# Two neighbouring tiles of conv layers one to three as one unit of five products

## The chip, the cores and the metric

The kernel runs on one core of one Trainium2 chip. The metric is the device time of one execution in microseconds (us). TensorE does the matmuls (here called products), VectorE and ScalarE elementwise work, GpSimd small powers and gathers; each engine works through its own queue in order, and the engines meet at semaphores. Results of TensorE land in PSUM, which this kernel cuts into 8 banks of 512 fp32 columns.

## The reference, cut to what matters

64 audio samples of 20000 values go through seven convolutions, each followed by a layernorm over the 128 channels and a GELU:

```python
for w, g, b, s in zip(conv_ws, ln_gs, ln_bs, strides):   # taps 10,3,3,3,3,2,2; strides 5,2,2,2,2,2,2
    h = conv1d(h, w, s)
    h = layernorm_over_channels(h, g, b)
    h = gelu(h)
out = layernorm(h) @ proj_w + proj_b                     # 62 tokens of 192 per sample
h = out + attention(layernorm(out))                      # linear attention, no softmax
h = h + experts(layernorm(h))                            # two routers, 4 + 4 experts
```

Layer 1's output at position p is w0 x[2p] + w1 x[2p+1] + w2 x[2p+2], a 128 x 128 weight for each tap; layers 2 to 4 have the same form.

## The kernel before

Samples are taken in pairs: 32 bodies, one per pair, of which 30 are a loop. Positions are spread over residue tiles: layer 0 leaves 16 tiles of 500 columns (2 samples x 250), tile r holding the positions r, r+16, ...; layer 1 has 8 such tiles, layer 2 four, layer 3 two, layers 4 to 7 one each (7 stands for the final layernorm, a product with the identity). A tile (layer, t) is a *slot*; a body has 18 slots in the order of the table `SLOTS`. So slot (1, t) reads layer 0's tiles 2t, 2t+1 and 2t+2, and its neighbour (1, t+1) reads 2t+2, 2t+3 and 2t+4: the middle one twice.

One slot goes round the engines thus. TensorE sums one product for each tap in a bank of `ps_y` (the bank is k % 2 for slot k; line 1123; `taps` issues all but the last, `conv` the last). ScalarE squares the bank into `sq` (549) and copies it into `ycp` (551). TensorE averages the squares over channels into `ps_v` (`colsum`, 1137). After every sixth slot VectorE makes 1/sqrt for the six (`newton`: `statistics`, thirteen operations in a chain, from line 736). Eight slots later (`LAG`) TensorE spreads the slot's values over 128 rows into the one bank `ps_r` (`bcast`, 1148), VectorE multiplies `ycp` by it (`normalise`, 759), and ScalarE applies scale, shift and GELU (`finish`, 561). (The weights are centred beforehand, so there is no mean to subtract.)

Between the slots stand other steps, put there by the table `EXTRA`, which is written by hand: `zmm`, `psum` and `pbc` make the input sums and the normalisation of the next pair (VectorE: 654 to 664 and 679); `l0` is a group of four layer-0 products into four banks (1086) whose four GELUs (542) ScalarE applies where `l0_gelu` stands; `att` is one of nine attention steps (TensorE in `ps_a`, 1158 and following; layernorms on VectorE from 698). The slots of one body belong to several pairs, upper layers to earlier ones: a pair comes out of attention `DEPTH` = 5 bodies after it began. All engines walk the same list, from `order()`, and each picks the steps that concern it, so the list sets the order of every queue. Layer 0's banks are `ps_a` and the three of `ps_l`; a group waits until attention has left `ps_a`, and attention after it until the first GELU of the group has read it.

After the last body an ending (`finish_order`) brings the slots and attention passes that are left to their end, and then follow routing, the experts and the stores, on other lines. The DMA queue of SP loads the pairs and writes the results.

The lines the steps turn on, of TensorE:

```python
pe.wait_ge(stat_seq, (i * NB + batch + 1) * STEPS)   # bcast: the statistics of its six slots
pe.wait_ge(norm_done, i * NS + k + YCOPIES)          # bcast: ps_r read by the normalise before
pe.wait_ge(sq_done, i * NS + k + 1)                  # colsum: the square
pe.wait_ge(l0_gelu, evicted)                         # attention: ps_a read by a layer-0 GELU
```

## Time and profile before

| | us |
|---|---|
| median of 3 runs | 3061.35 (3060.84 to 3062.22) |
| the profiled execution, its own time | 3063.12 |
| its span | 3061.3 |
| TensorE busy with matmuls / weight loads | 2741.0 (90%) / 1536.7 (50%) |
| VectorE busy | 1312.3 (43%) |
| ScalarE busy | 1453.0 (47%) |
| GpSimd busy | 181.0 (6%) |

The mean granted TensorE clock of the core is 0.946 of full speed. The shares are averages over parts with different limits: the loop of bodies takes about 2300 us from the first tenth of the run, then come the ending, routing and the experts. A matmul of fp32 is two records in the trace, so two products stand as "x4". In a row of the order of time, the brackets at the end give how long the engine had been idle before, and which engine's tile ended that.

### The profile page before, as it was taken

The page shows a single profiled execution, that of the slowest core. Times are in us where ns is not written, and L with a number is a line of the kernel's source. Part 1 is how long each engine was busy: PE and PEld are TensorE (multiplying, and loading weights), DVE is VectorE, ACT ScalarE, POOL GpSimd, SP SyncE. Part 2 cuts the span into 40 slices and gives each one's busy share as a digit, 9 for nine tenths or more (in the row PEclk, how much of TensorE's full clock was granted, in tenths as well). Part 3 has the DMA queues.
Part 4 walks back from the last instruction along what each step waited for, and adds up shares of the span by engine and source line. Part 5 has one row for each costly group of instructions (what it writes and reads, how often), then busy time and mean ns, then how long its engine had stood idle before and what let it go on. Part 6 is the DMA issues. An engine that isn't in the chain of part 4 may idle for free.

```text
span 3061.3 us, 51156 instructions
## 1 busy us (share of the span) xinstructions
PE 2741.0 (90%) x16516; PEld 1536.7 (50%) x16517; DVE 1312.3 (43%) x3802; ACT 1453.0 (47%) x2667; POOL 181.0 (6%) x216
## 2 busy tenths in 40 slices
PE   4999999999999999999999999999999863599970
PEld 2444444444444444444444444444444432589970
DVE  2444444444444444444444444444444444463341
ACT  1455555555555555555555555555555320123320
POOL 1000000000000000000000000000000000303412
PEclk8999999999999999999999999999999865699995
DMA  4000000000000000000000000000000003212212
GB/s 124 5 5 6 6 5 4 4 4 4 4 4 4 4 4 4 4 4 4 4 4 4 4 4 4 4 5 6 6 0 1 1 0 110 81 37 79 81 45 67
DMA packets 59427, 57.63 MB, mean 19 GB/s; under 512 B 12504, under 2 KB 55352, under 8 KB 59264
## 3 DMA queue, kind: packets, MB, share of 16 engines
q1 hardware_dynamic: 53248, 44.59, 5.3%
q0 software_dynamic: 6144, 12.59, 1.4%
q8 instruction: 20, 0.33, 0.0%
q14 instruction: 15, 0.12, 0.0%
HBM read 35.61 MB, written 21.53 MB: 19 GB/s over the span
## 4 chain that ended last, share of the span: by engine, by line
issue 83%; PE 10%; POOL 2%; DVE 1%; SPq 1%; DMA 1%; POOLq 0%; DVEq 0%; ACT 0%
PE ps_r L1271 2%; PE ps_l L1271 2%; PE ps_l L1261 1%; PE ps_l L1262 1%; PE ps_y L1261 1%; PE ps_y L1262 1%; POOL pool L514 1%; POOL trs L486 1%; SPq L424 0%; DMA pool<-in_w 0%; PE ps_a L1235 0%; SPq L425 0%; PE ps_v L1251 0%; POOL pool L475 0%; PE ps_v L1252 0%
## 5 line engine op out<-in xcount | busy, mean ns | idle before, releaser
L1123 PE MATMUL ps_y<-pool 128*128 128x500 f32 (+2 forms) x3264 | 1557.7, 587 | 13.5 <-ACT pool L561 10.6
L561 ACT ACTIVATE pool<-pool,aff_sb 128x500 f32<-128x500 f32 (+2 forms) x555 | 428.3, 772 | 890.2 <-DVE pool L759 890.1
L1123 PEld LDWEIGHTS ps_y<-pool 128*128 128x128 f32 x3264 | 542.1, 191 | 522.4 <-issue 461.7
L759 DVE TENSOR_TENSOR pool<-pool,ps_r 128x500 f32<-128x500 f32 (+1 forms) x591 | 360.5, 610 | 836.5 <-PE ps_r L1148 832.8
L549 ACT ACTIVATE pool<-ps_y 128x500 f32<-128x500 f32 (+1 forms) x591 | 308.8, 523 | 73.2 <-PE ps_y L1123 73.2
L1148 PEld LDWEIGHTS ps_r<-parts,select_sb 128*128 128x128 bf16 x2364 | 169.7, 97 | 288.5 <-issue 271.4
L551 ACT ACTIVATE pool<-ps_y 128x500 f32<-128x500 f32 (+1 forms) x591 | 313.5, 530 | 0.0
L542 ACT ACTIVATE pool<-ps_l,aff_sb 128x500 f32<-128x500 f32 x384 | 281.1, 772 | 0.0
L1137 PE MATMUL ps_v<-pool,mean_sb 128*32 128x125 f32 (+2 forms) x4728 | 234.8, 270 | 23.7 <-ACT pool L549 23.7
L1148 PE MATMUL ps_r<-parts,select_sb 128*128 128x125 bf16 (+2 forms) x2364 | 215.4, 213 | 13.8 <-DVE parts L748 8.3
L486 POOL TENSOR_TENSOR trs<-tv,mhalf 128x1 f32<-128x1 f32 x74 | 40.7, 550 | 2514.9 <-DVE tv L686 2514.9
L1086 PE MATMUL ps_a<-pool 32*128 32x500 f32 x256 | 143.6, 641 | 9.9 <-ACT pool L542 8.6
L1086 PE MATMUL ps_l<-pool 32*128 32x500 f32 x768 | 145.4, 641 | 0.0
L1137 PEld LDWEIGHTS ps_v<-pool,mean_sb 128*32 128x32 f32 x4728 | 93.4, 108 | 88.7 <-ACT pool L549 33.1
L542 ACT ACTIVATE pool<-ps_a,aff_sb 128x500 f32<-128x500 f32 x128 | 98.4, 768 | 50.9 <-PE ps_l L1086 50.9
L601 ACT ACTIVATE pool<-ps_l 128x512 f32<-128x512 f32 (+1 forms) x62 | 30.4, 491 | 152.3 <-PE ps_l L1262 150.1
L601 ACT ACTIVATE pool<-ps_y 128x512 f32<-128x512 f32 (+1 forms) x62 | 30.5, 491 | 132.9 <-PE ps_y L1262 132.9
L1261 PE MATMUL ps_y<-pool 128*128 128x128 f32 x372 | 75.1, 284 | 6.6 <-DVE pool L969 6.6
L1072 PEld LDWEIGHTS ps_l<-id_sb,pool 125*128 125x128 f32 x512 | 61.2, 196 | 35.2 <-DVE pool L664 35.2
L1072 PE MATMUL ps_l<-id_sb,pool 125*128 125x125 f32 x512 | 67.3, 286 | 10.1 <-DVE pool L664 10.1
L1261 PE MATMUL ps_l<-pool 128*128 128x128 f32 x372 | 74.1, 281 | 1.4 <-DVE pool L969 1.4
L1262 PE MATMUL ps_y<-pool 65*128 65x128 f32 x372 | 74.3, 282 | 0.0
(224 smaller groups left out, 2843.0 us busy)
## 6 DMA issues: line engine op xcount, KB each, us to landing
pool<-in_xt SPq DMA_DIRECT2D x480, 19.5 KB
xs_dram<-zrow SPq DMA_DIRECT2D x31, 192.0 KB, 2.8
pool<-xs_dram SPq DMA_DIRECT2D x62, 96.0 KB
pool<-in_w SPq DMA_DIRECT2D x8, 576.0 KB
yc_dram<-pool SPq DMA_DIRECT2D x34, 96.0 KB
pool<-in_w SPq DMA_DIRECT2D x8, 384.0 KB
out_dram<-h SPq DMA_DIRECT2D x8, 372.0 KB
yu_dram<-pool SPq DMA_DIRECT2D x28, 96.0 KB
```

What stands on the lines that cost most here:

```text
L542: nc.scalar.activation(act0[:, r, :, 0:Q], act_in, ACT.Gelu, bias=aff_sb[:, 1, 0:1], scale=aff_sb[:, 0, 0:1]).then_inc(l0_gelu, 1)
L549: nc.scalar.activation(sq[:, k % 2, 0:n], ps_y[:, k % 2, 0:n], ACT.Square).then_inc(sq_done, 1)
L551: nc.scalar.activation(ycp[:, k % YCOPIES, 0:n], ps_y[:, k % 2, 0:n], ACT.Identity).then_inc(ycopy_done, 1)
L561: nc.scalar.activation(dst, src, ACT.Identity if layer == 7 else ACT.Gelu, bias=aff_sb[:, 1, layer:layer + 1], scale=aff_sb[:, 0, layer:la ...
L759: nc.vector.tensor_tensor(nrm[:, k % 2, 0:n], ycp[:, k % YCOPIES, 0:n], ps_r[:, 0:n], ALU.mult).then_inc(norm_done, 1)
L1072: last = mm(ps_l[0:XR, h, j * BLK:(j + 1) * BLK], prx[0:BLK, m * XR:(m + 1) * XR], id_sb[0:BLK, 0:BLK], start=True, stop=True)
L1086: last = mm(l0_banks[q][:, 0:N], w0r[rows, j % 2, :], xnorm[rows, h, :], start=True, stop=True)
L1123: last = mm(ps_y[:, k % 2, 0:n].rearrange("p (b q) -> p b q", b=2), wcv[:, TAP0[layer] + tap, :], rows[tap], start=(tap == 0), stop=(tap = ...
L1137: last = mm(ps_v[QUAD * j:QUAD * (j + 1), 0:w], mean_sb[:, hot:hot + QUAD], sq[:, k % 2, j * w:(j + 1) * w], start=(row == 0), stop=(row = ...
L1148: last = mm(ps_r[:, j * w:(j + 1) * w], select_sb[:, j * BATCH + row, :], parts[:, batch % NB, 0:w], start=True, stop=True)
L1261: mm(at_f, w1_cur[k][:, 0, f * P:(f + 1) * P], xt_ch[k][:, 0, :], start=True, stop=False)
L1262: last = mm(at_f, w1_cur[k][0:CB + 1, 1, f * P:(f + 1) * P], xt_ch[k][0:CB + 1, 1, :], start=False, stop=True)
```

## The change

Two slots (layer, t) and (layer, t+1) of layers 1 to 3, t even, become one *unit*. With x0 to x4 the five tiles that they read, y_t = w0 x0 + w1 x1 + w2 x2 and y_t+1 = w0 x2 + w1 x3 + w2 x4 are written as

```python
shared = (w0 + w2) x2
y_t    = w1 x1 + w0 (x0 - x2) + shared
y_t+1  = w1 x3 + w2 (x4 - x2) + shared
```

which are five products, two differences and two additions, where there were six products. TensorE issues `odd` (w1 x1 in `ps_y` bank 0), `mid` (`shared`, in a new bank `ps_c`), `even` (w0 times the difference, in bank 0), and `second` (both of y_t+1, in bank 1). VectorE makes both differences at the unit's start into `diff` (line 877) and adds `shared` to each bank, into `ycp` (885). ScalarE copies `ps_c` to SBUF (641, `share`), and its square reads `ycp` (656) after the addition; the copy of each `ps_y` bank goes. Slots of layers 4 to 7 stay single and use `ps_c`.

The list is a new table `UNITS` of eleven units (18 slots as before), `order()` is written anew, and the extra steps stand at other places: attention steps 6 to 8 of a pair move into the next body, `DEPTH` becomes 4, the statistics stand ahead of the normalise on VectorE in a unit. Layer 0's four banks are now `ps_c`, the two of `ps_w` and, last, `ps_a`; attention waits for the GELU that reads `ps_a`, and `mid` for the one that reads `ps_c`. The output goes in sixteen stores, not eight. `wmid` = w0 + w2 is added once, at the start.

```diff
-SLOTS = [(1, 0), (1, 1), (1, 2), (2, 2), (1, 3), (1, 4), (2, 3), (1, 5), (4, 0), (1, 6), (1, 7), (7, 0),
...
+UNITS = [(1, 0), (2, 0), (2, 2), (4, 0), (6, 0), (1, 2), (1, 4), (1, 6), (3, 0), (5, 0), (7, 0)]
+TURN = {1: 0, 2: 1, 3: 1, 4: 2, 5: 2, 6: 3, 7: 3}
...
+PAIRED = 3
+def slots_of(unit):
+    layer, t = unit
+    return [(layer, t), (layer, t + 1)] if layer <= PAIRED else [unit]
...
-DEPTH = 5
+DEPTH = 4
 YCOPIES = 9
 ATT = 9
+ATT_AT = {5: 0, 6: 1, 7: 2, 8: 3, 9: 4, 10: 5, 0: 6, 1: 7, 2: 8}
+LATE_ATT = 6
...
-EXTRA = {0: "z", 1: "s", 2: "b", 3: "a0", 4: "l0 e0 e1", 5: "e2 e3 a1", 6: "a2", 7: "", 8: "l1 e4 e5", 9: "e6 e7 a3",
...
+def order(first, with_next):
     out = []
-    for s in range(NS):
-        out.append(("taps", s))
-        if s >= LAG or not first:
-            out.append(("bcast", s - LAG))
-        if s >= 1 or not first:
-            out.append(("colsum", s - 1))
-            if s % BATCH == 0:
-                out.append(("newton", s // BATCH - 1))
-        out.append(("conv", s))
-        for word in EXTRA[s].split():
-            what, n = KINDS[word[0]], int(word[1:] or 0)
-            if what == "att" or with_next:
-                out.append((what, n))
+    for u, unit in enumerate(UNITS):
...
+        if u == 0 and with_next:
+            out.append(("zmm", 0))
+        if unit[0] <= PAIRED:
+            out += [("odd", k), ("mid", k), ("even", k)] + sums
+            if k >= LAG or not first:
+                out.append(("bcast", k - LAG))
+            out += att + [("second", k)]
+            if u in PREP_AFTER and with_next:
+                out.append((PREP_AFTER[u], 0))
+            if k + 1 >= LAG or not first:
+                out.append(("bcast", k + 1 - LAG))
+            if u in L0_AFTER and with_next:
+                out.append(("l0", L0_AFTER[u]))
+                out += [("l0_gelu", n) for n in range(GROUPS * L0_AFTER[u], GROUPS * (L0_AFTER[u] + 1))]
+        else:
+            out += att + sums
+            if k >= LAG or not first:
+                out.append(("bcast", k - LAG))
+            out.append(("single", k))
     return out
+def unit_steps(k):
+    return [(what, k) for what in ("odd", "mid", "even", "second")] if slot_of(k)[0] <= PAIRED else [("single", k)]
...
-        ps_l = psum("ps_l", [P, 3, 512])
+        ps_c = psum("ps_c", [P, 512])
+        ps_w = psum("ps_w", [P, 2, 512])
...
+        l0_banks = [ps_c, ps_w[:, 0, :], ps_w[:, 1, :], ps_a]
+        up_banks = [ps_w, ps_y]
+        out_banks = [ps_r, ps_c]
...
+            def share(i, k):
+                act.wait_ge(shared_ready, i * (NP // 2) + added_before(k) // 2 + 1)
+                if not (isinstance(i, int) and i * NP + added_before(k) == 0):
+                    act.wait_ge(added, i * NP + added_before(k))
+                nc.scalar.activation(shared, ps_c[:, 0:N], ACT.Identity).then_inc(c_done, 1)
             def squares(i, k):
                 T = i * NS + k
-                n = SPREAD.get(slot_of(k)[0], N)
-                act.wait_ge(y_ready, T + 1)
-                nc.scalar.activation(sq[:, k % 2, 0:n], ps_y[:, k % 2, 0:n], ACT.Square).then_inc(sq_done, 1)
-                act.wait_ge(norm_done, T + 1)
-                nc.scalar.activation(ycp[:, k % YCOPIES, 0:n], ps_y[:, k % 2, 0:n], ACT.Identity).then_inc(ycopy_done, 1)
+                layer, _ = slot_of(k)
+                n = SPREAD.get(layer, N)
+                if layer > PAIRED:
+                    act.wait_ge(y_ready, T + 1)
+                    act.wait_ge(norm_done, T + 1)
+                    nc.scalar.activation(ycp[:, k % YCOPIES, 0:n], ps_c[:, 0:n], ACT.Identity).then_inc(c_done, 1)
+                    act.wait_ge(c_done, i * NU + unit_at(k) + 1)
+                else:
+                    act.wait_ge(added, i * NP + added_before(k) + 1)
+                if not (isinstance(T, int) and T < 2):
+                    act.wait_ge(summed, T - 1)
+                nc.scalar.activation(sq[:, k % 2, 0:n], ycp[:, k % YCOPIES, 0:n], ACT.Square).then_inc(sq_done, 1)
...
+            by_tap = wcv[:, 0:3 * PAIRED, :].rearrange("p (l t) c -> p l t c", t=3)
+            nc.vector.tensor_tensor(wmid, by_tap[:, :, 0, :], by_tap[:, :, 2, :], ALU.add).then_inc(w_center, 1)
...
+            def differences(i, k):
+                layer, t = slot_of(k)
+                at_d = diff_place(k)
+                pairs_at = [x for x in range(-NS, k) if PAIR_TILES[x % NS if x < NS else x] % 2 == 0
+                            and slot_of(x)[0] <= PAIRED and diff_place(x % NS if x < 0 else x) == at_d]
+                if not isinstance(i, int) or i * NS + pairs_at[-1] >= 0:
+                    dve.wait_ge(y_ready, i * NS + pairs_at[-1] + 2)
+                counts = [source(layer, 2 * t + d, k) for d in (0, 2, 4)]
+                if layer == 1:
+                    dve.wait_ge(l0_gelu, i * RES0 + max(counts))
+                elif not isinstance(i, int) or i * NS + max(counts) > 2:
+                    dve.wait_ge(gelu_done, i * NS + max(counts))
+                for a in range(2):
+                    nc.vector.tensor_tensor(wide(diff[:, at_d, a, :]), tile(layer, 2 * t + 4 * a), tile(layer, 2 * t + 2),
+                                            ALU.subtract).then_inc(diff_ready, 1)
+            def add_shared(i, k, first):
+                dve.wait_ge(y_ready, i * NS + k + 1)
+                dve.wait_ge(c_done, i * NU + unit_at(k) + 1)
+                dve.wait_ge(norm_done, i * NS + k + 1)
+                nc.vector.tensor_tensor(ycp[:, k % YCOPIES, :], ps_y[:, 0 if first else 1, 0:N], shared,
+                                        ALU.add).then_inc(added, 1)
...
+                if att_read:
+                    pe.wait_ge(c_done, (i - 1) * NU + u + 1)
+                    pe.wait_ge(*att_read)
...
+            def odd(i, k):
                 layer, t = slot_of(k)
+                need(i, layer, 2 * t + 1, k)
+                if not isinstance(i, int) or i * NP + added_before(k) > 0:
+                    pe.wait_ge(added, i * NP + added_before(k) - 1)
+                product(ps_y[:, 0, 0:N], wcv[:, TAP0[layer] + 1, :], tile(layer, 2 * t + 1), True, False)
+            def middle(i, k, evicted):
+                layer, t = slot_of(k)
+                need(i, layer, 2 * t + 2, k)
+                c_free(i, k, evicted)
+                product(ps_c[:, 0:N], wmid[:, layer - 1, :], tile(layer, 2 * t + 2), True, True).then_inc(shared_ready, 1)
+            def c_free(i, k, evicted):
+                if not isinstance(i, int) or i * NU + unit_at(k) > 0:
+                    pe.wait_ge(c_done, i * NU + unit_at(k))
+                pe.wait_ge(l0_gelu, evicted)
+            def even(i, k):
+                layer, t = slot_of(k)
+                pe.wait_ge(diff_ready, i * NP + added_before(k) + 1)
+                product(ps_y[:, 0, 0:N], wcv[:, TAP0[layer], :], wide(diff[:, diff_place(k), 0, :]),
+                        False, True).then_inc(y_ready, 1)
...
+            def second(i, k):
+                layer, t = slot_of(k)
+                need(i, layer, 2 * t + 3, k)
+                if not isinstance(i, int) or i * NP + added_before(k) > 0:
+                    pe.wait_ge(added, i * NP + added_before(k))
+                product(ps_y[:, 1, 0:N], wcv[:, TAP0[layer] + 1, :], tile(layer, 2 * t + 3), True, False)
+                pe.wait_ge(diff_ready, i * NP + added_before(k) + 2)
+                product(ps_y[:, 1, 0:N], wcv[:, TAP0[layer] + 2, :], wide(diff[:, diff_place(k), 1, :]),
+                        False, True).then_inc(y_ready, 1)
...
+                c_free(i, k, evicted)
                 if not isinstance(i, int) or i * NS + last >= 0:
                     pe.wait_ge(gelu_done, i * NS + last + 3)
+                for x, (t, a) in enumerate(rows):
...
+                        attention(n, k, (n - 1) * NS + AT[7, 0] + 3, a_evicted)
+                        att_read = ((dve_seq, n * ATT_LINKS + LINK0 + {0: 1, 3: 4}[k]) if k in (0, 3)
+                                    else (att_sb, n * ATT + k + 2))
                     elif what == "l0":
-                        l0_group(i + 1, k, attended)
-                        evicted = (i + 1) * RES0 + GROUPS * k + 1
+                        l0_group(i + 1, k, u, att_read)
+                        c_evicted = (i + 1) * RES0 + GROUPS * k + 1
+                        a_evicted = (i + 1) * RES0 + GROUPS * (k + 1)
```

Three places of the order. First VectorE, from the end of the next pair's 1/sqrt (line 664 before, 775 after) in a body. Before:

```order
L664 SCALAR_TENSOR_TENSOR pool<-pool 125x1024 [waits newton]
L758 REGISTER_ALU [waits gelu_done,bcast_ready]
L759 TENSOR_TENSOR pool<-pool,ps_r 128x500 [waits ycopy_done]
L679 TENSOR_TENSOR pool<-ps_l,pool 128x1000 [waits pbc_ready]
L758 REGISTER_ALU [waits gelu_done,bcast_ready]
L759 TENSOR_TENSOR pool<-pool,ps_r 128x500 [waits ycopy_done]
```

And after, the same place, which is the start of unit (2, 2):

```order
L775 SCALAR_TENSOR_TENSOR pool<-pool 125x1024 [waits newton]
L897 REGISTER_ALU [waits gelu_done,bcast_ready]
L898 TENSOR_TENSOR pool<-pool,ps_r 128x500 [waits added]
L875 REGISTER_ALU [waits y_ready]
L877 TENSOR_TENSOR pool<-pool 128x500 [waits gelu_done]
L877 TENSOR_TENSOR pool<-pool 128x500
L882 REGISTER_ALU
L883 REGISTER_ALU [waits y_ready]
L885 TENSOR_TENSOR pool<-ps_y,pool 128x500 [waits norm_done,c_done]
L897 REGISTER_ALU [waits gelu_done,bcast_ready]
L898 TENSOR_TENSOR pool<-pool,ps_r 128x500 [waits added]
```

Behind the 1/sqrt and one normalise there now stand the two differences that the unit's products read, and then an addition that waits for TensorE and ScalarE.

Second ScalarE, around the first group of layer-0 GELUs (line 542 before, 634 after). Before:

```order
L549 ACTIVATE pool<-ps_y 128x500 [waits y_ready]
L551 ACTIVATE pool<-ps_y 128x500 [waits norm_done]
L540 ISA
L542 ACTIVATE pool<-ps_a,aff_sb 128x2x250 [waits l0_ready]
L542 ACTIVATE pool<-ps_l,aff_sb 128x2x250 [waits l0_ready]
L557 REGISTER_ALU
L561 ACTIVATE pool<-pool,aff_sb 128x124 [waits norm_done]
L549 ACTIVATE pool<-ps_y 128x500 [waits y_ready]
```

And after:

```order
L656 ACTIVATE pool<-pool 128x500 [waits summed,added]
L662 REGISTER_ALU
L666 ACTIVATE pool<-pool,aff_sb 128x2x250 [waits norm_done]
L632 ISA
L634 ACTIVATE pool<-ps_c,aff_sb 128x2x250 [waits l0_ready]
L634 ACTIVATE pool<-ps_w,aff_sb 128x2x250 [waits l0_ready] x2
L634 ACTIVATE pool<-ps_a,aff_sb 128x2x250 [waits l0_ready]
L638 REGISTER_ALU
L641 ACTIVATE pool<-ps_c 128x500 [waits added,shared_ready]
```

The four GELUs stood two and two around a slot's work, the bank of `ps_a` first; now all four stand together, `ps_a` last, behind a square and a GELU that wait for VectorE, and the copy of the next unit's shared product stands behind them.

Third TensorE, around the last layer-0 group of a body (line 1086 before, 1236 after). Before:

```order
L1123 MATMUL ps_y<-pool 128x124
L1081 REGISTER_ALU
L1082 REGISTER_ALU [waits l0_gelu]
L1086 MATMUL ps_a<-pool 128x500 [waits att_sb]
L1086 MATMUL ps_l<-pool 128x500 x3
L1121 REGISTER_ALU [waits gelu_done]
L1123 MATMUL ps_y<-pool 128x500 [waits ycopy_done]
L1123 MATMUL ps_y<-pool 128x500
```

And after:

```order
L1231 REGISTER_ALU [waits l0_gelu]
L1232 REGISTER_ALU [waits c_done]
L1236 MATMUL ps_c<-pool 128x500 [waits dve_seq]
L1236 MATMUL ps_w<-pool 128x500 x2
L1236 MATMUL ps_a<-pool 128x500
L1326 REGISTER_ALU
L1327 REGISTER_ALU [waits att_sb]
L1345 MATMUL ps_a<-pool 128x128 [waits l0_gelu]
L1346 MATMUL ps_a<-pool 64x64
```

Two products of the next slot followed the group; now attention step 4 does, in the bank that the group has just written last.

## Rows read from the trace of the kernel before

**Rows 1.** The table of equal stretches: us, each engine's busy time (instructions), granted clock, DMA

```profile
1242.99:1316.37 73.38, 71.66 (x427) 35.94 (x426) 32.43 (x91) 41.20 (x77) 1.10 (x2) 1.00 0.02 4
2343.68:2402.58 58.90, 58.03 (x342) 29.17 (x341) 26.30 (x77) 30.17 (x59) 1.10 (x2) 1.00 0.00 1
2402.58:2579.50 176.92, 113.09 (x494) 63.61 (x494) 67.96 (x237) 37.46 (x88) 5.50 (x10) 0.61 0.02 7
```

**Rows 2.** TensorE in order of time inside a body: start us, duration, what

```profile
1262.17 0.68 PE L1086 MATMUL ps_a<-pool 32*128 32x500 f32 x1
...
1263.22 1.95 PE L1123 MATMUL ps_y<-pool 128*128 128x500 f32 x4
...
1266.70 1.84 PE L1123 MATMUL ps_y<-pool 128*128 128x500 f32 x4
1268.39 0.38 PE L1148 MATMUL ps_r<-parts,select_sb 128*128 128x125 bf16 x4
1268.70 0.42 PE L1137 MATMUL ps_v<-pool,mean_sb 128*32 128x125 f32 x8
1269.05 1.10 PE L1123 MATMUL ps_y<-pool 128*128 128x500 f32 x2
1269.99 0.39 PE L1164 MATMUL ps_a<-pool 128*128 128x128 f32 x2
...
1271.44 1.95 PE L1123 MATMUL ps_y<-pool 128*128 128x500 f32 x4
1273.23 0.28 PE L1148 MATMUL ps_r<-parts,select_sb 128*128 128x62 bf16 x4
```

**Rows 3.** Groups by shape: busy us, mean ns | idle before, what ended it

```profile
L561 ACT ACTIVATE pool<-pool,aff_sb 128x500 f32<-128x500 f32 x486 | 391.1, 805 | 805.0 <-DVE pool L759 805.0
L759 DVE TENSOR_TENSOR pool<-pool,ps_r 128x500 f32<-128x500 f32 x486 | 326.7, 672 | 729.4 <-PE ps_r L1148 729.4
...
L551 ACT ACTIVATE pool<-ps_y 128x500 f32<-128x500 f32 x486 | 280.6, 577 | 0.0
L549 ACT ACTIVATE pool<-ps_y 128x500 f32<-128x500 f32 x486 | 276.9, 570 | 63.6 <-PE ps_y L1123 63.6
```

**Rows 4.** VectorE in order of time inside the same body

```profile
1249.74 0.22 DVE L654 TENSOR_SCALAR pv<-ps_l 125x64 f32<-125x64 f32 x1 [1.81 <-PE ps_l L1064]
...
1253.16 0.67 DVE L759 TENSOR_TENSOR pool<-pool,ps_r 128x500 f32<-128x500 f32 x1
1255.38 1.20 DVE L679 TENSOR_TENSOR pool<-ps_l,pool 128x1000 f32<-128x1000 f32 x1 [1.55 <-PE ps_l L1072]
...
1259.00 0.36 DVE L698 TENSOR_TENSOR pool<-ps_a,pool 128x192 f32<-128x192 f32 x1 [0.95 <-PE ps_a L1158]
...
1261.39 0.67 DVE L759 TENSOR_TENSOR pool<-pool,ps_r 128x500 f32<-128x500 f32 x1
...
1268.89 0.67 DVE L759 TENSOR_TENSOR pool<-pool,ps_r 128x500 f32<-128x500 f32 x1 [3.31 <-PE ps_r L1148]
1269.49 0.28 DVE L736 TENSOR_SCALAR pool<-ps_v 128x125 f32<-128x125 f32 x1
...
1273.63 0.41 DVE L759 TENSOR_TENSOR pool<-pool,ps_r 128x248 f32<-128x248 f32 x1
```

**Rows 5.** ScalarE in order of time, two layer-0 GELUs

```profile
1267.64 1.44 ACT L542 ACTIVATE pool<-ps_l,aff_sb 128x500 f32<-128x500 f32 x2
```

**Rows 6.** TensorE in order of time, in the ending

```profile
2412.27 0.38 PE L1148 MATMUL ps_r<-parts,select_sb 128*128 128x125 bf16 x4 [0.86 <-DVE pool L759]
...
2421.97 5.37 PE L1123 MATMUL ps_y<-pool 128*128 128x500 f32 x6
2427.13 0.61 PE L1164 MATMUL ps_a<-pool 128*128 128x128 f32 x2
```

**Rows 7.** The table of equal stretches, in the ending

```profile
2464.00:2466.00 2.00, 0.99 (x7) 0.66 (x6) 1.79 (x7) 0.00 (x0) 0.00 (x0) 0.78 0.00 0
2466.00:2468.00 2.00, 0.00 (x0) 0.00 (x0) 1.92 (x7) 0.00 (x0) 0.00 (x0) 0.50 0.00 0
```

More of the change, by code:

```diff
@@ new lines, in finish_order @@
+    todo = [("att", (1, k)) for k in range(ATT)]
+    passes = 1
+    for step, units in enumerate(LAST):
+        slots = [x for unit in units for x in slots_of(unit)]
+        if step:
+            k = a
+            for unit in units:
+                out += unit_steps(k)
+                out += [todo.pop(0)] if todo else []
+                out += [("colsum", x) for x in range(k, k + len(slots_of(unit)))]
+                k += len(slots_of(unit))
+            out.append(("newton", NB + step))
+        out += [todo.pop(0) for _ in range(min(len(todo), 2))]
+        for k in range(a, a + len(slots)):
+            out.append(("bcast", k))
+            if slot_of(k)[0] == 7:
+                passes += 1
+                todo += [("att", (passes, x)) for x in range(ATT)]
+            elif todo:
+                out.append(todo.pop(0))
+        a += len(slots)
@@ L136, in batch_of @@
+    return out + todo
 def batch_of(k):
@@ L563, in finish, with body @@
                                      scale=aff_sb[:, 0, layer:layer + 1]).then_inc(gelu_done, 1)
-            def body(i, first=False, last=False, with_next=True):
-                for what, k in order(first, last, with_next):
-                    if what == "conv":
+            def body(i, first=False, with_next=True):
+                for what, k in order(first, with_next):
+                    if what == "mid":
+                        share(i, k)
+                    elif what in ("even", "single"):
                         squares(i, k)
+                    elif what == "second":
+                        squares(i, k + 1)
                     elif what == "bcast":
@@ L583, in _ @@
                 body(j + 1)
-            body(PAIRS - 1, last=True, with_next=False)
+            body(PAIRS - 1, with_next=False)
             for what, k in finish_order():
-                if what == "conv":
+                if what == "mid":
+                    share(PAIRS - 1, k)
+                elif what in ("even", "single"):
                     squares(PAIRS - 1, k)
+                elif what == "second":
+                    squares(PAIRS - 1, k + 1)
                 elif what == "bcast":
@@ new lines, in product @@
+            def product(bank, w, rows, start, stop):
+                return mm(wide(bank), w, rows, start=start, stop=stop)
+            def odd(i, k):
+                layer, t = slot_of(k)
+                need(i, layer, 2 * t + 1, k)
[7 more added lines that the diff above has]
+                product(ps_c[:, 0:N], wmid[:, layer - 1, :], tile(layer, 2 * t + 2), True, True).then_inc(shared_ready, 1)
```

335 lines of the change are left out of this document (188 added, 147 removed).

## The prediction

> **What bounds the kernel now.** I read first the table of equal stretches, one body of the loop to a stretch, because the loop is most of the run. A body (one pair of samples) takes 73.38 us, and TensorE is busy in 71.66 of them at a granted clock of 1.00; VectorE works 32.43 us and ScalarE 41.20 us [rows 1]. So TensorE is the bound, with 1.7 us of waits in a body. Body 31, which prepares no successor, takes 58.9 us and the ending after it 176.9 us [rows 1].
>
> Then TensorE's order of time inside a body, for the price of its steps [rows 2]: two products of 500 columns take 1268.39 - 1266.70 = 1.69 us, so one is 0.845; two with the seam to the next form 1.79; the lookup of rstd (`bcast`) 0.31; the column sums 0.35; attention step 2 1.45; a layer-0 group 1.05. The groups by shape give the elementwise prices [rows 3]: VectorE multiplies 500 columns in 0.67, ScalarE takes 0.81 for a GELU and 0.57 to 0.58 for a square or copy. VectorE's order of time gives its long pieces [rows 4]: statistics of six slots 1273.63 - 1269.49 = 4.14, the layer-0 rsqrt 1253.16 - 1249.74 = 3.42, the multiplication of 1000 columns 1.20, an attention layernorm 1261.39 - 1259.00 = 2.39. VectorE starts 0.2 after TensorE's lookup ends (1268.70 to 1268.89) [rows 2, 4]; I take that for every such handover and 0.05 for the others. Two layer-0 GELUs take 1.44 [rows 5]; for four I take 2.75, an estimate between the doubled pair (2.88) and four starts 0.65 apart.
>
> The Trainium skill (Perfetto Trace Analysis, Identifying the Most-Contended Engine) says that matmul busy time misjudges TensorE's headroom and asks for the busy share of the weight loads. Here that share is 35.94 of 73.38 us [rows 1]; by that rule TensorE would have half its time in reserve, seven products fewer would return nothing, and the sum below would be 6 us a body higher. Products that start 0.845 us apart without a gap [rows 2] speak against it.
>
> **What the change removes and adds.** Seven units of two tiles need 5 products each, not 6: 7 x 0.845 = 5.9 us less TensorE work in a body. There are also fewer seams (0.1 each, 1.79 against 1.69); I take 1.1 less. That leaves 71.66 - 5.9 - 1.1 = 64.6 us of TensorE work.
> VectorE gains 14 differences and 14 additions. Neither stands in the trace; the nearest row is the 500-column multiplication, 0.67 [rows 3]; below stands half of the 1000-column one, 0.60, above ScalarE's slowest of that size, 0.81. At 0.67 they are 28 x 0.67 = 18.8 us, so VectorE comes to 51 us a body (start to start I take 0.60 in a chain). ScalarE loses 7 copies (4 us); its squares now read SBUF, between 0.57 and 0.81 (I take 0.6), and wait for the additions. They hide behind products except at (6,0) and (7,0), where 0.81 would add 0.4 us in all. GpSimd's powers are called in the same places and hide as before. On busy time alone everything fits under 64.6. What decides is order: VectorE and ScalarE run their queues in order, and TensorE now waits for them inside each unit.
>
> **The walk through one body.** I follow the order as built, and compare, from one common event, when TensorE is ready and when the other engines release it. The waits:
> - (1,0), even product: VectorE first multiplies the new pair's sums (0.2 + 1.2), then makes the difference (0.67); TensorE has two products. 0.4.
> - (1,0), second lookup needs the first normalise, for `ps_r` is one bank. From the even product's end VectorE needs 0.2 + 0.67 (addition) + 4.14 (statistics, now ahead of the normalise) + 0.67 = 5.7; TensorE has the column sums of a small slot (0.2, an estimate from 0.35), lookup 0.3, attention step 6 (0.9, an estimate from step 2) and two products 1.75 = 3.2. 2.5.
> - (2,0), even product: after that normalise VectorE still has layernorm 2.39, addition, normalise and difference, 4.2 with overlap; TensorE has a lookup and two products, 2.05. 2.15.
> - (2,2), even product: behind the rsqrt: 0.2 + 3.42 + 0.60 + 0.67 = 4.9 against 2.0. 2.9.
> - (4,0): multiplication 1.2, normalise and GELU stand between the layer-0 means and its input: 1.0 before its lookup and 0.5 before its products. 1.5.
> - (6,0): the column sums of (4,0) need ScalarE's copy and square (0.6 + 0.6), and ScalarE's queue has the GELU of a slot that VectorE normalises only after 4.14 of statistics. Ready at 5.1 after the unit (4,0) began, released at 7.9. 2.8.
> - (1,4), shared product: its bank waits for the first layer-0 GELU. From the even product of (1,2): addition 0.9, normalise to 1.5, layernorm to 3.9, second addition to 4.5, square to 5.1, GELU to 5.9, first layer-0 GELU to 6.6; TensorE is ready at 4.95. 1.65.
> - (1,6): 0.75 likewise; then 2.0 at the second lookup (share copy 0.7 late behind four GELUs, addition, statistics, normalise: 6.1 against 4.2 of work); then 1.0, since layer 0 needs `ps_a` read, and ScalarE reads it only after the late normalise's GELU. 3.7.
> - (3,0): 0.3. (5,0): attention step 4 now needs all four GELUs of the layer-0 group just before it, `ps_a` being the last of its banks: 0.45 of ScalarE's backlog + 2.75 + 0.1. 3.3.
> - (7,0): copy, then square, before the column sums. 0.5.
> Together 0.4 + 2.5 + 2.15 + 2.9 + 1.5 + 2.8 + 1.65 + 3.7 + 0.3 + 3.3 + 0.5 = 21.7. The body becomes 64.6 + 21.7 = 86.3 us at full clock.
>
> **The clock.** In the ending, TensorE was busy in 0.99 of 2 us, then idle; the granted clock went to 0.78 and then 0.50, the lower level, 1.2 GHz [rows 7]. A lookup that waits for the normalise before it (0.86 idle of 1.24) stands ahead of the first fall, and at the lower level three products take 2427.13 - 2421.97 = 5.16 us, 1.72 each, 0.87 more than at 2.4 GHz [rows 6]. The body before has no such stretch. The new one has seven waits of 1.6 us or more. If the clock falls at five of them for two products each, that is 5 x 2 x 0.87 = 8.7; about half falls where TensorE would wait anyway. I take 4, with 0 and 14 as ends. Body: 90.3 us, 16.9 more.
>
> **Small terms.** The first and last body have no layer-0 group or no lookups at their side of the pipeline; I take half the loss, 8 each. The ending runs four whole attention passes after the last body, not five, but takes (2,0) and (2,2) whole into it; an estimate of a pass is 176.9 / 5 = 35, so -35 to +20; I take -8, with the finer output stores inside it (same bytes, sixteen transfers, not eight). The wider start (one addition of weights on VectorE, under 1 us) is hidden in these.
> Sum: 30 x 16.9 + 16 - 8 = +515 us. The profiled execution took 3063.12 us (span 3061.3 and 1.8 around it), so 3578; the median of the runs shown is 1.8 lower: 3576.
>
> **The rivals.**
> - *The waits, but no clock fall.* For it: the loop's 1.7 us of waits a body leave the clock at 1.00 [rows 1]. Against it: [rows 7]. 30 x 12.9 + 8 = +395: 3456.
> - *The clock stays low longer*, because the next wait comes before it recovers; 10 us of the body's slow work uncovered instead of 4, and slower evictions start later. 30 x 23.6 + 8: 3780 at the far end.
> - *Faster: TensorE stays the bound.* Mechanism: VectorE runs ahead in the units without additions, (4,0), (6,0), (5,0), (7,0), and has differences and normalises ready. Then 64.6 + 1.7 = 66.3 us a body: -7.1 x 32 - 8 = -235: 2826. It decides from the point at which VectorE's chain between two units' first differences is under TensorE's work of the unit; for (1,0) I count 10 us against 7.7, and VectorE cannot run ahead, since each normalise waits for a lookup that TensorE issues in the same unit. So it can hold only if statistics and layernorm overlap with other work, which in-order queues exclude.
>
> **How the numbers follow.** Waits with partly fallen clock: 0.64, own range 3480 to 3700. Without the clock 0.18, clock low longer 0.10, faster 0.06, no change 0.02. The walk adds prices and takes few overlaps; with waits a seventh shorter (3.2 us a body) the second case is 3456 - 96 = 3360, which is the lower end; the near part of the third makes the upper, 3730. A measurement of this kernel can tell about 0.2% from no change; the slower cases are far beyond it: faster 0.06, same 0.02, slower 0.92.
>
> **What would show it.** A body of 84 to 96 us with TensorE busy near three quarters of it and 32 x 7 x 2 = 448 fewer product records or thereabouts; TensorE waiting for VectorE's differences at (2,0) and (2,2), for the normalise ahead of the second lookup at (1,0) and (1,6), for layer-0 GELUs at (1,4) and at attention step 4, for the square of (4,0); VectorE busy near 51 us a body at 0.67 an operation. Granted clock below 1.00 in the loop decides between the first two cases. A body under 74 us would make the walk wrong; VectorE operations far from 0.67 would make its sizes wrong.

## The result and the profile after

The changed kernel takes 3722.46 us (3719.96 to 3725.49, 4 runs) against 3061.1 of the kernel before (3060.07 to 3062.22): a ratio of 1.2161, 95% interval 1.214 to 1.2182. That is slower, as forecast, by 661 us where 515 were expected. The time lies within the range of the prediction (3360 to 3730), at its upper end, and outside the likeliest case's own (3480 to 3700).

The row of stretches for one body of the loop, from the end of one even product of (1,0) to the next; columns: stretch, length, busy time and instructions of TensorE, its weight loads, VectorE, ScalarE and GpSimd, granted clock, DMA share, GB/s. It answers to the body in [rows 1].

```profile
1010.07:1105.63 95.56, 76.09 (x413) 38.58 (x413) 49.29 (x118) 40.26 (x69) 1.10 (x2) 0.86 0.02 3
```

A body has grown from 73.38 to 95.56 us, 22.18 more; thirty of them are 665 us, so all of the loss is in the loop, and the first and last body and the ending come out about even. TensorE is busy in 76.09 us, more than before, though it has seven products fewer: the granted clock is 0.86. VectorE's 49.29 are near the 51 forecast.

Where TensorE waited in this body, from its order of time (start, duration, what; in brackets the idle time before it and what ended that):

```profile
1009.03 1.10 PE L1247 MATMUL ps_y<-pool 128*128 128x500 f32 x2 [0.20 <-DVE pool L877]
...
1015.74 0.40 PE L1321 MATMUL ps_r<-parts,select_sb 128*128 128x125 bf16 x4 [2.31 <-DVE pool L898]
...
1019.87 1.11 PE L1247 MATMUL ps_y<-pool 128*128 128x500 f32 x2 [2.00 <-DVE pool L877]
...
1031.79 2.04 PE L1247 MATMUL ps_y<-pool 128*128 128x500 f32 x2 [2.79 <-DVE pool L877]
...
1044.35 0.29 PE L1321 MATMUL ps_r<-parts,select_sb 128*128 128x62 bf16 x4 [1.09 <-DVE pool L898]
1045.27 2.75 PE L1247 MATMUL ps_c<-pool 128*128 128x500 f32 x6 [0.64 <-ACT pool L666]
1050.46 0.42 PE L1311 MATMUL ps_v<-pool,mean_sb 128*32 128x125 f32 x8 [2.43 <-ACT pool L656]
...
1062.38 1.11 PE L1247 MATMUL ps_c<-pool 128*128 128x500 f32 x2 [1.66 <-ACT pool L634]
...
1069.96 1.11 PE L1247 MATMUL ps_c<-pool 128*128 128x500 f32 x2 [0.54 <-ACT pool L634]
...
1077.66 0.39 PE L1321 MATMUL ps_r<-parts,select_sb 128*128 128x125 bf16 x4 [1.57 <-DVE pool L898]
1079.00 1.19 PE L1236 MATMUL ps_c<-pool 32*128 32x500 f32 x1 [0.95 <-ACT pool L622]
...
1093.22 0.80 PE L1345 MATMUL ps_a<-pool 128*128 128x128 f32 x2 [3.29 <-ACT pool L634]
```

Twelve waits, 19.47 us together: in order the even product of (1,0), the second lookup of (1,0), the even products of (2,0) and (2,2), lookup and products of (4,0), the sums of (4,0), `mid` of (1,4) and (1,6), second lookup and layer-0 group of (1,6), and attention step 4. The fourth row shows the other part of the loss: two records of one product last 2.04, where the third row has 1.11 for the same thing.

The same body cut where the clock changes (columns as above):

```profile
1013.40:1021.00 7.60, 3.29 (x15) 1.26 (x18) 6.08 (x18) 2.66 (x4) 0.55 (x1) 1.00 0.00 0
1021.00:1024.80 3.80, 3.80 (x25) 2.21 (x26) 1.52 (x3) 1.69 (x3) 0.00 (x0) 0.55 0.00 0
1024.80:1031.30 6.50, 4.20 (x26) 2.70 (x24) 4.60 (x13) 0.74 (x2) 0.00 (x0) 1.00 0.00 0
1031.30:1041.70 10.40, 9.91 (x41) 6.01 (x42) 3.22 (x6) 3.20 (x5) 0.00 (x0) 0.51 0.00 0
1041.70:1051.80 10.10, 5.94 (x54) 3.41 (x54) 6.40 (x18) 2.85 (x5) 0.00 (x0) 1.00 0.15 29
1051.80:1055.10 3.30, 3.30 (x5) 1.28 (x4) 0.78 (x2) 0.93 (x4) 0.00 (x0) 0.50 0.04 9
1055.10:1079.00 23.90, 19.18 (x118) 8.37 (x116) 15.04 (x37) 14.25 (x25) 0.55 (x1) 1.00 0.00 0
1079.00:1082.60 3.60, 3.60 (x10) 1.35 (x11) 1.17 (x2) 2.64 (x5) 0.00 (x0) 0.53 0.00 0
1082.60:1092.80 10.20, 7.33 (x45) 2.96 (x43) 3.33 (x7) 6.43 (x11) 0.00 (x0) 0.99 0.00 0
1092.80:1099.80 7.00, 6.58 (x38) 4.93 (x38) 1.29 (x3) 1.96 (x4) 0.00 (x0) 0.52 0.00 0
```

Five stretches at the lower level (1.2 GHz), 28.1 us together, each behind waits; TensorE is busy in 27.2 of them, and what it does there takes about twice its time, so up to 13.6 us. Some of that it would have waited anyway.

VectorE's two new operations, in the groups by shape (busy us, mean ns, then idle before): both cost what the nearest row promised, 0.67 [rows 3].

```profile
L885 DVE TENSOR_TENSOR pool<-ps_y,pool 128x500 f32<-128x500 f32 x454 | 307.5, 677 | 765.3 <-PE ps_y L1247 593.1 <-ACT pool L641 167.9
L877 DVE TENSOR_TENSOR pool<-pool 128x500 f32<-128x500 f32 x454 | 286.0, 671 | 0.0
```

### The profile page after: what moved, and what is told of

Same layout as the page of the kernel before. It is cut to its first block, busy times and chain, and to the rows that moved or that the text cites. A ratio compares the mean times of both kernels' runs of the same rounds, so it can differ in the third digit from the quotient of the medians.

```text
span 3723.7 us, 55088 instructions
## 1 busy us (share of the span) xinstructions
PE 2858.0 (77%) x16042; PEld 1606.7 (43%) x16043; DVE 1855.6 (50%) x4689; ACT 1423.5 (38%) x2437; POOL 179.9 (5%) x214
## 4 chain that ended last, share of the span: by engine, by line
issue 82%; PE 12%; DVE 2%; POOL 2%; SPq 1%; DMA 0%; ACT 0%; POOLq 0%; DVEq 0%; ACTq 0%
PE ps_r L1466 2%; PE ps_c L1466 2%; PE ps_y L1456 1%; PE ps_w L1456 1%; PE ps_y L1457 1%; PE ps_w L1457 1%; POOL pool L606 1%; POOL trs L573 1%; PE ps_y L1247 1%; PE ps_c L1247 0%; SPq L511 0%; DMA pool<-in_w 0%; PE ps_a L1430 0%; DVE pool L898 0%; PE ps_v L1446 0%
## 5 line engine op out<-in xcount | busy, mean ns | idle before, releaser
L1247 PE MATMUL ps_y<-pool 128*128 128x500 f32 x1816 | 1070.3, 698 | 157.9 <-DVE pool L877 157.9
L885 DVE TENSOR_TENSOR pool<-ps_y,pool 128x500 f32<-128x500 f32 x454 | 307.5, 677 | 765.3 <-PE ps_y L1247 593.1
L656 ACT ACTIVATE pool<-pool 128x500 f32<-128x500 f32 (+2 forms) x592 | 337.6, 570 | 716.8 <-DVE pool L885 671.1
L1247 PEld LDWEIGHTS ps_y<-pool 128*128 128x128 f32 x1816 | 356.0, 220 | 590.2 <-issue 306.1
L1247 PE MATMUL ps_c<-pool 128*128 128x500 f32 (+2 forms) x1004 | 464.2, 571 | 89.4 <-ACT pool L634 68.2
L898 DVE TENSOR_TENSOR pool<-pool,ps_r 128x500 f32<-128x500 f32 (+2 forms) x592 | 359.8, 608 | 270.4 <-PE ps_r L1321 264.6
L1247 PEld LDWEIGHTS ps_c<-pool 128*128 128x128 f32 x1004 | 200.3, 222 | 285.9 <-ACT pool L634 133.2
L877 DVE TENSOR_TENSOR pool<-pool 128x500 f32<-128x500 f32 x454 | 286.0, 671 | 0.0
L634 ACT ACTIVATE pool<-ps_w,aff_sb 128x500 f32<-128x500 f32 x256 | 180.9, 759 | 0.0
L1236 PE MATMUL ps_w<-pool 32*128 32x500 f32 x512 | 174.0, 762 | 0.0
## 6 DMA issues: line engine op xcount, KB each, us to landing
pool<-in_xt SPq DMA_DIRECT2D x480, 19.5 KB
```

The lines of the kernel that those rows point to most:

```text
L634: nc.scalar.activation(act0[:, r, :, 0:Q], act_in, ACT.Gelu, bias=aff_sb[:, 1, 0:1], scale=aff_sb[:, 0, 0:1]).then_inc(l0_gelu, 1)
L656: nc.scalar.activation(sq[:, k % 2, 0:n], ycp[:, k % YCOPIES, 0:n], ACT.Square).then_inc(sq_done, 1)
L877: nc.vector.tensor_tensor(wide(diff[:, at_d, a, :]), tile(layer, 2 * t + 4 * a), tile(layer, 2 * t + 2), ALU.subtract).then_inc(diff_ready, 1)
L885: nc.vector.tensor_tensor(ycp[:, k % YCOPIES, :], ps_y[:, 0 if first else 1, 0:N], shared, ALU.add).then_inc(added, 1)
L898: nc.vector.tensor_tensor(nrm[:, k % 2, 0:n], ycp[:, k % YCOPIES, 0:n], ps_r[:, 0:n], ALU.mult).then_inc(norm_done, 1)
L1236: last = mm(l0_banks[q][:, 0:N], w0r[rows, j % 2, :], xnorm[rows, h, :], start=True, stop=True)
```

## The experiments

The theory after the result: a body is 64.6 us of TensorE work, 19.5 us of waits that VectorE's and ScalarE's orders cause, and some 11 us of low clock that the waits cause. The rivals: the clock falls for another reason; the waits come from dependences, which no order removes; each wait only hides the next. Every edit below is made to the changed kernel, and, but for `fill` and the two like it, none adds or leaves out an operation.

**Filling the waits.** On TensorE's queue, ahead of what waits:

```diff
+            def fill(i, what, k, att_read):
+                n, bank = FILL.get((what, k), (0, None))   # n: 2, 2, 3, 1, 2, 1, 1, 3 at eight waits
...
+                for _ in range(n):                         # bank: one that nothing reads then
+                    mm({"w": ps_w[:, 1, 0:N], "a": ps_a[:, 0:N], "y": ps_y[:, 0, 0:N]}[bank],
+                       id_sb[:], wqkv_sb[:, 0, 0:N], start=True, stop=True)
...
+                    if not first and with_next:            # the 30 bodies of the loop
+                        fill(i, what, k, att_read)
```

> The changed kernel with 15 products more in each body of the loop, of 500 columns, into banks that nothing reads at that time, put on TensorE's queue just ahead of its eight longest waits (two ahead of the second lookup of (1,0), two and three ahead of the even products of (2,0) and (2,2), one and two around (4,0), one and one in (1,6), three ahead of attention step 4). Each group is shorter than the wait that it stands in, so that the waits end when they did. Theory A, the waits let the clock fall and the fallen clock costs about 11 us of the 95.6 us body: the granted clock of the loop returns to 1.00 and, with more work, the body falls to 64.6 + about 20 = 85 us, the time to 3722 - 30 x 10.5 = about 3405 (3370 to 3450). Rival B, the clock falls for something else than idle TensorE (the mix of products, the load of the whole core): the clock stays at 0.86 or lower, the added products at 1.7 us each no longer fit, and the time is 3722 or more.

Measured 3399.86 us (3398.99 to 3400.74), granted clock 1.00 in the body:

```profile
1002.85:1087.20 84.35, 77.40 (x443) 37.60 (x443) 49.17 (x119) 40.01 (x70) 1.09 (x2) 1.00 0.02 4
```

Fifteen products more in a body, and it is 11.2 us shorter. Theory A holds: the waits let the clock fall in this kernel, and the falls cost 11.2 us of 95.56. Seven of the 29 whole bodies of this trace, 86.0 us long, keep one fall, each time behind the wait of 1.67 at `mid` of (1,4), the longest that was not filled (the other 22 have this wait and no fall):

```profile
868.48:871.91 3.43, 1.76 (x8) 0.65 (x5) 2.49 (x5) 2.67 (x5) 0.00 (x0) 1.00 0.00 0
871.91:875.32 3.41, 3.41 (x20) 1.16 (x18) 0.62 (x1) 1.82 (x4) 0.00 (x0) 0.50 0.00 0
```

The row of the whole body also gives the true work: 84.35, less 15 x 0.845 = 12.7 added, less 6.8 of waits left (eleven rows like those above), is 64.9 us; the forecast had 64.6.

**Filling one wait.** The same with `n` = 3 at attention step 4 alone.

> The changed kernel with three products more in each body of the loop, all inside the 3.29 us wait of attention step 4, into a bank that nothing reads at that time. The wait stays and only TensorE's idleness in it goes. Moving step 4 behind its neighbour gained 302 us (9.7 a body), of which the shorter waits are some 2.2 a body. Theory A, a fall of the clock also moves the places of the next falls, and this one holds the whole pattern in place: filled, the body loses 6 to 8 us, 3470 to 3540. Rival B, each fall is local: the 7.0 us at the lower level behind this wait cost 3.5, 3722 - 31 x 3.5 = 3615 (3600 to 3630).

Measured 3606.77 us (3606.48 to 3607.06): 115.7 less, 3.9 in each of the 30 bodies that are filled (the expectation counts 31), with the wait itself as long as before but full. By its time that is rival B: the fall costs half of the 7.0 us that follow it. It is not quite local, as two bodies in a row show:

```profile
880.07:972.20 92.13, 76.52 (x419) 37.35 (x419) 49.30 (x119) 40.05 (x69) 1.10 (x2) 0.89 0.01 3
972.20:1061.06 88.86, 73.20 (x419) 35.20 (x419) 49.24 (x119) 40.07 (x69) 1.10 (x2) 0.92 0.02 4
```

Most bodies are like the first, 3.4 us shorter than 95.57; six of 29 are like the second, in which the clock is also low for less time behind the wait at (2,2).

**Filling two waits.** `n` = 2 and 3 at the even products of (2,0) and (2,2) alone; then the same kernel again, in more executions.

> The changed kernel with five products more in each body, two in the wait of the even product of (2,0) and three in that of (2,2); the differences stay where they are. Moving these differences gained 310 us: 10 a body, of which the waits are 4.8. Theory A, as with step 4: filling alone keeps what the move gained on the clock, 5 to 7 us a body, 3505 to 3570, though no wait got shorter. Rival B, the move gained through the order on VectorE and the clock is a by-product: 2 us or less, 3660 to 3722.

> The same kernel as in the run before (five products more, in the waits of the even products of (2,0) and (2,2)), which took 3622.5 in one execution and 3520.7 in another, at mean clocks of 0.868 and 0.898. Theory A, where the falls of the clock lie repeats from body to body and depends on how the loop is met, so that one program has two or more patterns: the times fall near 3521 and near 3622, each more than once, and none between. Rival B, 3622 was a chance: all lie within 0.5% of 3521.

Nine executions of the one program, on two chips, both of which gave both times: six took 3516.75 to 3524.55 at mean clocks of 0.894 to 0.898, three 3619.02 to 3624.10 at 0.868 and 0.869, none between. So theory A of the first: filling alone gives 202 us (3722 - 3520), 6.7 a body. Of theory A of the second, the two groups of times are shown; that they are two patterns of falls is argued from the mean clocks. The only profiles taken are of the longer one, in which every body has the same falls; the shorter one's falls, and what picks between the two, stay open. The other kernels ran two to four times each, and a second time of theirs may have been missed.

**Differences earlier.** In VectorE's list:

```diff
+    out.remove(("odd", 2))
+    out.insert(out.index(("second", 0)), ("odd", 2))   # (2,0): ahead of (1,0)'s second addition
+    if with_next:
+        out.remove(("odd", 4))
+        out.insert(out.index(("psum", 0)), ("odd", 4))  # (2,2): ahead of the layer-0 rsqrt
```

> The changed kernel with two steps moved on VectorE alone: the differences of (2,0) stand ahead of the second addition of (1,0), and those of (2,2) ahead of the layer-0 rsqrt. Theory A, the body is a chain of hand-overs between VectorE, ScalarE and TensorE in which the next link comes late when one goes: the waits at the even products of (2,0) and (2,2), 4.8 us, go, but 1.2 us of differences now delay the addition and square of (1,1), and the rsqrt ahead of the normalise in (2,2); about 1.5 us of the waits is gained, and some of the low clock after them: a body of 90 to 93 us, 3560 to 3650. Rival B, the place of the differences is the cost as its waits show it: 4.8 us and the 7 us that the low clock after them costs: body 84 to 86, 3380 to 3430.

Measured 3412.13 us (3411.65 to 3412.60): rival B. A body, and its waits at the lookups of (2,2) and the sums of (4,0):

```profile
1002.52:1086.78 84.26, 69.60 (x412) 35.27 (x412) 48.92 (x119) 40.11 (x70) 1.10 (x2) 0.92 0.02 4
```

```profile
1015.99 0.39 PE L1333 MATMUL ps_r<-parts,select_sb 128*128 128x125 bf16 x4 [0.96 <-DVE pool L910]
...
1029.23 0.42 PE L1323 MATMUL ps_v<-pool,mean_sb 128*32 128x125 f32 x8 [1.42 <-ACT pool L668]
```

Both waits at the differences are gone; one new wait of 0.96 stands behind the rsqrt, and the sums' wait is shorter behind products at the lower level. All waits are 84.26 - 69.60 = 14.7 us, 4.8 less. The rest of the 11.3, 6.5, is the clock: TensorE is busy for that much less. (The falls lie in other places from body to body here, and the bodies take 84.4 to 86.1 us.) My theory A had the next link take the gain back; it took a fifth.

**Statistics later.** Each `newton` behind the normalise that it stood ahead of, on VectorE:

```diff
+    for batch, k in ((-1, 1 - LAG), (0, 6 - LAG), (1, 13 - LAG)):
+        if ("newton", batch) in out and ("bcast", k) in out:
+            out.remove(("newton", batch))
+            out.insert(out.index(("bcast", k)) + 1, ("newton", batch))
```

> The changed kernel with the three statistics of a body moved behind the normalise that they stood ahead of, on VectorE alone (behind the second normalise of (1,0) and (1,6), behind the one of (4,0)). The waits that rest on them directly are 2.31 (second lookup of (1,0)), 1.57 (second lookup of (1,6)) and 2.43 (column sums of (4,0)), 6.3 us. Theory A: the 4.1 us of statistics then stand ahead of the differences of (2,0) and of the normalise of (6,0), and those come late instead: no more than 1.5 us gained in a body, 3660 to 3725. Rival B: the statistics find idle VectorE time behind the normalise; 6.3 us and 2 to 4 us of low clock go: 3410 to 3480.

Measured 3531.27 us (3529.82 to 3532.72), between the two. A body, and three of its waits that changed:

```profile
1049.12:1138.15 89.03, 70.35 (x413) 35.58 (x413) 49.34 (x119) 40.30 (x69) 1.09 (x2) 0.92 0.02 4
```

```profile
1049.12 2.04 PE L1258 MATMUL ps_y<-pool 128*128 128x500 f32 x2 [4.56 <-DVE pool L888]
...
1076.26 0.42 PE L1322 MATMUL ps_v<-pool,mean_sb 128*32 128x125 f32 x8 [1.42 <-ACT pool L667]
...
1106.09 1.11 PE L1258 MATMUL ps_y<-pool 128*128 128x500 f32 x2 [1.94 <-DVE pool L888]
```

The second lookups of (1,0) and (1,6) no longer wait, but the even product of (2,0) waits 4.56 for its differences, not 2.00, and the one of (3,0), which had no wait, 1.94. Waits are 89.03 - 70.35 = 18.7 us, hardly less than 19.5: on the waits theory A was right. The body is 6.5 us shorter with waits 0.8 shorter; the rest goes with the granted clock, 0.92 in this body, not 0.86.

**Attention behind its neighbour.** In `order()`, so for all engines:

```diff
-            out += att + sums
+            out += sums
             if k >= LAG or not first:
                 out.append(("bcast", k - LAG))
-            out.append(("single", k))
+            out += [("single", k)] + att
```

> The changed kernel with attention steps 4 and 5 behind the products of (5,0) and (7,0), not ahead of them. The wait of step 4 for all four layer-0 GELUs is 3.29, and 7 us of low clock follow it. Theory A: column sums, lookup and products of (5,0), some 3 us of TensorE work, now stand in that wait; two thirds of it go (the lookup's bank and the sums still wait a little), and the low clock after it with them: 2.6 + 2 to 3 us a body, 3550 to 3610. Rival B: the wait is only moved, because step 5, in (7,0), then waits for VectorE's masks of step 4: 3700 to 3725.

Measured 3420.54 us (3419.15 to 3421.93): more than either expected. The 3.29 became 0.29 and 0.83, as theory A had it: some 65 us of 302 (2.2 in each of 30 bodies), and 116 us would be the fall behind it, by the kernel above. The remaining 120 lie elsewhere, as two bodies in a row show at the even product of (2,2):

```profile
1020.96 2.04 PE L1247 MATMUL ps_y<-pool 128*128 128x500 f32 x2 [2.80 <-DVE pool L877]
...
1107.61 1.11 PE L1247 MATMUL ps_y<-pool 128*128 128x500 f32 x2 [2.80 <-DVE pool L877]
```

The same wait of 2.80 at the same place is followed by the lower level in the one and by the full clock in the next. (The first is one of three such bodies of 29; the other 26 are like the second. In the changed kernel all have the fall.) Whether a wait costs clock hangs on more than its length, and an edit at one wait can take away falls at others.

**Both moves together.** `diff` and `att` in one kernel.

> Both moves of the two runs before in one kernel: the differences of (2,0) ahead of the second addition of (1,0) and those of (2,2) ahead of the layer-0 rsqrt on VectorE; attention steps 4 and 5 behind the products of (5,0) and (7,0). Apart they gave 3412 and 3420 against 3722, 310 and 302 less. Theory A, waits and the low clock that follows them are two costs, and the clock's 11.5 us a body can be won only once: waits 4.8 and 2.2 go (7.0), and nearly all low clock with them (11): 95.6 - 18 = 78 us, 3180 (3150 to 3260). Rival B, the gains add up because each removes its own low clock: 3722 - 612 = 3110, and below.

Measured 3305.29 us (3305.00 to 3305.59). Neither. Two kinds of body take turns, with waits of 14.8 and 13.5 us:

```profile
1044.97:1126.14 81.17, 66.42 (x413) 33.05 (x413) 48.96 (x119) 39.78 (x70) 1.10 (x2) 0.98 0.02 4
1126.14:1208.81 82.67, 69.14 (x412) 34.18 (x413) 49.04 (x119) 39.69 (x70) 1.10 (x2) 0.94 0.02 4
```

Theory A was right that the gains don't add: of the 11.2 us that the clock cost, `diff` alone had taken back 6.5 and `att` some 7.9 ((302 - 65) / 30), and in the first of these bodies TensorE is busy 9.7 us less than in the changed kernel. It was wrong about the waits: 4.7 and 5.9 us went, not 7.0. With no fall just ahead of them, the sums of (4,0) wait 2.43 again, not 1.42 as in `diff`, since TensorE comes to them earlier; and in the first of the two bodies two more waits stand, 1.2 together.

**VectorE's queue in another order.** A written list for the loop, VectorE alone; the differences stand up to a unit ahead, statistics and layernorms where TensorE is busy for long:

```diff
+VECTOR = [... "odd:0 zmm:0 even:0 bcast:-8 newton:-1 second:0 bcast:-7 odd:2 att:6 bcast:-6 even:2 odd:4 ..."]
-                for what, k in order(first, with_next):
+                for what, k in order_on(VECTOR, first, with_next):   # the steps of order(), sorted by the list
```

> The changed kernel with VectorE's queue alone put into another order in the loop (the same operations; differences a unit or more ahead, statistics and layernorms behind what TensorE waits for); TensorE and ScalarE keep theirs. Theory A, VectorE's order is what the body waits for at the lookups, differences and sums, some 11 of its 19.5 us of waits, and the low clock goes with them; the waits on ScalarE's queue (layer-0 GELUs at (1,4), (1,6) and attention step 4, 6 us, with the low clock after step 4) stay: 64.6 + 8 + 3 to 5 = 76 to 78 us, 3110 to 3200. Rival B, it is the dependence of the operations, not their order: at most the 1.5 of the statistics gained beyond the moved differences, 3340 to 3420.

Measured 3205.74 us (3205.17 to 3206.31): theory A, a little above. Of TensorE's idle time 78.50 - 67.82 = 10.7 us are left, and the longest wait is the one that VectorE has no part in:

```profile
1008.58:1087.08 78.50, 67.82 (x412) 34.75 (x413) 48.84 (x119) 40.03 (x70) 1.10 (x2) 0.93 0.02 4
```

```profile
1067.90 0.79 PE L1355 MATMUL ps_a<-pool 128*128 128x128 f32 x2 [3.29 <-ACT pool L644]
```

**All three queues in another order.** The same for ScalarE and TensorE; VectorE's list differs in places from the one above too, so that the step from that kernel to these is not ScalarE's and TensorE's alone. The second kernel is another set of lists.

```diff
+SCALAR = [... "mid:8 l0_gelu:0 bcast:0 l0_gelu:1 l0_gelu:2 bcast:1 even:8 l0_gelu:3 mid:10 att:1 second:8 ..."]
+TENSOR = [... "even:14 bcast:7 att:3 l0:3 second:14 single:16 colsum:13 colsum:14 bcast:8 att:4 colsum:15 ..."]
```

> The same operations in another order on all three queues in the loop: VectorE as before, ScalarE with layer-0 GELUs spread between squares and GELUs, TensorE with shared products, column sums and attention steps moved by a unit at most. Theory A, five products do fit: nothing but order made the changed kernel slow, TensorE's 64.6 us of work become the body with 1 to 3 us of waits and a clock of 1.00: 66 to 68 us, 3722 - 30 x 28.5 = 2870 (2830 to 2930), below the kernel before. Rival B, the additions and shares keep TensorE waiting in any order (bank ps_y 0 must be added before the next odd product): 74 us or more, 3060 or more.

> A second order of the three queues, found in the same way and with other places for some ten steps. Theory A (order alone decides, and many orders do): within 1% of the other, 2830 to 2950. Rival B, the result hangs on single places, so that an order that differs in ten of them has a wait of 2 us or more and low clock after it: 3000 or more.

Measured 2817.00 us (2815.5 to 2818.45) and 2831.66 (2830.65 to 2832.67): 0.5% apart, the first a little below its expected range. Against the kernel before the first is 0.920 (95% interval 0.9185 to 0.9216): the same operations as the changed kernel, 905 us less, and 245 less than before. One body, and its longest wait:

```profile
1011.52:1077.15 65.63, 63.75 (x413) 32.41 (x413) 48.66 (x118) 39.35 (x70) 1.09 (x2) 1.00 0.02 5
```

```profile
1045.06 0.68 PE L1259 MATMUL ps_c<-pool 32*128 32x500 f32 x1 [0.65 <-DVE pool L835]
```

TensorE is the bound again, with 1.9 us of waits; VectorE's 48.66 us now lie beside it. Theory A: order alone made the changed kernel slow.

The clock is full in 22 of the 29 whole bodies of this trace. The other seven take 67.3 us, with one stretch at 1.2 GHz each, and ahead of none of these stretches does a wait stand:

```profile
537.50:540.93 3.43, 3.43 (x24) 2.75 (x23) 2.83 (x9) 1.62 (x3) 0.00 (x0) 1.00 0.00 0
540.93:544.35 3.42, 3.42 (x5) 1.42 (x6) 3.28 (x9) 0.59 (x1) 0.00 (x0) 0.50 0.00 0
```

TensorE had been busy without a break (the last wait stands 26 us earlier), and 16 of the 24 records of the first row are the eight products of 8 columns that `psum` makes. They stand just ahead of all seven falls, and of those of the second kernel, which has such a fall in 14 of 29 bodies: much of its 15 us more. But the other bodies have the same eight products, and so has the kernel before, whose clock is 1.00 in all of its loop. So waits are not all that lets the clock fall, and what decides here stays open.

## Why the prediction was right, and where its size was off

- *TensorE's work, 64.6 us.* 64.9 in the filled body. Right.
- *448 product records fewer.* The groups of the page have 1816 in `ps_y` and 1004 in `ps_c`, against 3264: 444 fewer. Right.
- *VectorE at 0.67 an operation, 51 us a body.* 0.671 and 0.677, and 49.29. Right.
- *The walk, 21.7 us of waits.* 19.47, place by place: (1,0) 0.20 and 2.31 for 0.4 and 2.5; (2,0) 2.00 for 2.15; (2,2) 2.79 for 2.9; (4,0) 1.09 + 0.64 for 1.5; (6,0) 2.43 for 2.8; (1,4) 1.66 for 1.65; (1,6) 0.54 + 1.57 + 0.95 for 3.7; (5,0) 3.29 for 3.3; at (3,0) and (7,0) none for 0.8 (in the filled kernel, at full clock, the one of (7,0) is there with 0.42). That every hand-over was walked in queue order is why it came out.
- *The clock, 4 us.* This is the term that was mis-sized: 11.2 by the filled kernel. Five falls in a body were forecast, and five there are; but I took two products for each (17.2 us at the lower level in all, 8.7 of them added) and half of the effect as hidden. The stretches at the lower level are 28.1 us, from 3.3 to 10.4 long and 3.3 products each on the mean, and only about 2.4 of 13.6 us were hidden. With 11.2 in place of 4, 19.5 in place of 21.7 and 64.9 in place of 64.6 the body is 95.6 us, 22.2 more. The clock's miss is 7.2 x 30 = 216 us; the walk, too long by 66 us, and the small terms hid part of it, which was luck.
- *The small terms*, +8 us: about -4 measured (661 less 665). Within what they were given.
- *The rivals.* "The waits, but no clock fall", 3456, is the filled kernel in all but name: 3400. "The clock stays low longer" took 10 us, and the time lies nearest to it; it had a chance of 0.10 and should have had the place of the first. Its size came true and its reason did not: the clock was back at 1.00 between any two of the five stretches, ahead of the next wait. (Its 23.6 a body is 12.9 and 10 and 0.7 that no row prices.) "Faster", 2826, fell with the order as built; but its sum is what the reordered kernel reached (2817). The reason given against it, that in-order queues exclude overlap of statistics and layernorm with other work, was wrong as a rule: they exclude it for one order.
- *The weight loads' share.* The Trainium skill (Perfetto Trace Analysis, Identifying the Most-Contended Engine) judges TensorE's headroom by the share of peak arithmetic and by the busy share of the weight loads. By the second alone, which the prediction took, half of TensorE's time was in reserve and seven products fewer would return nothing. The reordered body has 32.41 us of loads in 65.63, still half, and is 7.75 us shorter than the body before: here that share misleads.

## What to carry to other kernels

Here a trade of TensorE work for VectorE work was decided by order, not by busy time: VectorE and ScalarE had room, and the same operations took 3722 or 2817 us. Walk each hand-over through the in-order queues first, and put what TensorE will ask for next (differences, normalises) ahead of long chains that nobody waits for yet. Then price TensorE's waits twice, once as idle time and once as clock, and test the second by filling the wait with work that nothing reads.

## What the runs showed that was not expected

A kernel became 322 us faster by 15 useless products a body. One program, run nine times on two chips, took either about 3520 or about 3621 us, with a mean clock of about 0.895 or 0.869; why is open. A wait of 2.80 us was followed by the lower level in one body and not in the next, and in the fastest kernel the clock fell seven times with TensorE busy without a break.
